# Spread rows of the split operands and an unrolled pipeline for linear attention, on one core

## The edit

The parts of q and k go to partitions 0, 4, 5 and 1 of every group of eight instead of to four runs of 16 neighbouring partitions; the peak rows are partitions 2 and 3, and the zeros that were written to partitions 64 to 127 are written to all 128. The contents and the number of copies stay. Linear attention is written out for all 8 pairs, with a position for each step of a pair on each engine, one pair every 23 positions. Its first normalisation and that of the router move from DVE to ACT (as scale and shift; DVE makes the shift), the bank of the context is now that of the heads' output, k and q are turned through one bank, and the router has a bank (`bank_r`) for logits and ranks. In both routed stages the scattered rows are waited for by those who need them, not by POOL after each pair.

```diff
--- before.py
+++ after.py
-SPLIT_ROWS = 4 * DH
+PART_STEP = P // DH
+PART_AT = (0, 4, 5, 1)
+PEAK_ROW = 2
...
                 sp.wait_ge(split_cleared, 1)
                 for buffer in range(RING):
-                    sp.dma_start(keep.split[1][SPLIT_ROWS:SPLIT_ROWS + 2, buffer, :, :].bitcast(F32),
+                    sp.dma_start(keep.split[1][PEAK_ROW:PEAK_ROW + 2, buffer, :, :].bitcast(F32),
                                  keep.ones[0:2 * HEADS * IMG_TILES, :]).then_inc(ones_here, 16)
                 sp.wait_ge(ones_here, 16 * RING)
...
                 for operand in keep.split:
                     for buffer in range(RING):
                         last = nc.scalar.activation(
-                            operand[SPLIT_ROWS:P, buffer, :, :].rearrange("p h n -> p (h n)")
+                            operand[:, buffer, :, :].rearrange("p h n -> p (h n)")
                             .rearrange("p (r n) -> p r n", n=P),
-                            keep.zero_row[SPLIT_ROWS:P, :].unsqueeze(1).to_broadcast([P - SPLIT_ROWS, HEADS * IMG_TILES, P]),
+                            keep.zero_row[:].unsqueeze(1).to_broadcast([P, HEADS * IMG_TILES, P]),
                             ACT.Copy)
                 last.then_inc(split_cleared, 1)
...
-                    for at in (2 * part + i if o == 0 else part + 2 * i for i in range(2)):
-                        sp.dma_start(split[o][at * DH:(at + 1) * DH, buffer, :, :].bitcast(F32),
+                    for block in (2 * part + i if o == 0 else part + 2 * i for i in range(2)):
+                        sp.dma_start(split[o][PART_AT[block]:P:PART_STEP, buffer, :, :].bitcast(F32),
                                      parts[o][part][:, p * PIXELS:(p + 1) * PIXELS].bitcast(F32))\
                             .then_inc(spread_here[o][part][p], 16)
...
                             router.invert(pool, q + 1)
                         for q in due(g, 65):
-                            router.scatter(pool, q + 1)
-                        for q in due(g, 73):
-                            router.free_rows(pool, 16 * router.segments * (q + 1))
+                            router.mark_rows(pool, q + 1)
+                            for j in range(PAIR_TILES):
+                                router.scatter(pool, q + 1, j)
+                if router:
+                    router.await_rows(pool, PAIRS)
...
+    SPAN = 23
...
-        bank_k, bank_q, bank_x, bank_v, bank_kT, bank_ctx, bank_o, bank_y = (
-            mem.bank(f"l_bank_{b}") for b in ("k", "q", "x", "v", "kT", "ctx", "o", "y"))
-        names = ("w_ready w_turned ln_var ln_rstd xh_ready xhT_ready xnT_ready k_ready q_ready v_ready "
-                 "k_peaked k_exped k_turned kT_ready q_lessened q_exped q_softened q_turned qT_ready v_copied "
-                 "context_made context_ready o_made oT_ready y_ready bias_added t_done")
-        s = {n: mem.sem(f"l_{n}") for n in names.split()}
-        link, link_norm, link_peak = Chain(mem, "l_dve"), Chain(mem, "l_norm"), Chain(mem, "l_peak")
-        apart, apart_pool = Apart(mem, "l_apart"), Apart(mem, "l_apart_pool")
+        bank_x, bank_k, bank_q, bank_v, bank_turned, bank_o, bank_y, bank_r = (
+            mem.bank(f"l_bank_{b}") for b in ("x", "k", "q", "v", "turned", "o", "y", "r"))
...
+        ticks = range(0, SPAN * PAIRS + 80)
+
+        def due(tick, offset):
+
+            q, rest = divmod(tick - offset, SPAN)
+            return (q,) if rest == 0 and 0 <= q < PAIRS else ()
...
-                def turn(t):
-                    if not t.last:
-                        add_bias(t.ahead)
-                    if t.has_after:
-                        invert(t.after)
-                    router.invert(pool, t.now)
-                    if not t.first:
-                        router.free_rows(pool, router.scatter(pool, t.behind))
...
+                for g in ticks:
+                    for q in due(g, 0):
+                        invert(q)
+                    for q in due(g, 8):
+                        add_bias(q)
+                        if q == 0:
+                            router.make_pads(pool)
+                    for q in due(g, 43):
+                        router.invert(pool, q + 1)
+                    for q in due(g, 68):
+                        router.mark_rows(pool, q + 1)
+                        router.scatter(pool, q + 1, 0)
+                    for q in due(g, 75):
+                        router.scatter(pool, q + 1, 1)
+                    for q in due(g, 76):
+                        router.scatter(pool, q + 1, 2)
+                    for q in due(g, 78):
+                        router.scatter(pool, q + 1, 3)
+                router.await_rows(pool, PAIRS)
...
+                def shift_in(q):
+                    dve.wait_ge(ln_rstd, q + 1)
+                    nc.vector.scalar_tensor_tensor(shift[q % 2][:], moments[:, :, 0], -1.0, rstd[q % 2][:], ALU.mult,
+                                                   ALU.mult).then_inc(shift_ready, 1)
...
-                def turn(t):
-                    if not t.last:
-                        norm(t.ahead)
-                    soften(t.now)
-                    if not t.first:
-                        router.norm(dve, t.behind)
-                    finish_context(t.now)
-                    if t.has_after:
-                        moments_of(t.after)
-                    if not t.last:
-                        peaks(t.ahead)
-                    if not t.first:
-                        router.choose(dve, t.behind, bank_x)
-                    add_out(t.now)
-                    if not t.first:
-                        router.rows_of(dve, t.behind, bank_x)
-                    dve.wait_ge(s["t_done"], t.now)
-                    router.moments_of(dve, t.now)
...
+                for g in ticks:
+                    for q in due(g, 0):
+                        stats_in(q)
+                    for q in due(g, 4):
+                        aggregate(q)
+                        if q == 0:
+                            place_weights()
+                    for q in due(g, 7):
+                        shift_in(q)
+                        if q == 0:
+                            router.set_up(dve)
+                    for q in due(g, 18):
+                        peak_k(q)
+                        peak_q(q)
+                    for q in due(g, 20):
+                        lessen_q(q)
+                    for q in due(g, 25):
+                        sum_q(q)
+                    for q in due(g, 28):
+                        invert_sums(q)
+                        soften_q(q)
+                        finish_context(q)
+                    for q in due(g, 36):
+                        add_out(q)
+                    for q in due(g, 40):
+                        dve.wait_ge(t_done, q + 1)
+                        router.stats_of(dve, q + 1, range(PAIR_TILES))
+                    for q in due(g, 42):
+                        router.aggregate(dve, q + 1)
+                    for q in due(g, 47):
+                        router.shift(dve, q + 1)
+                    for q in due(g, 55):
+                        router.choose_top(dve, q + 1, bank_r)
+                        router.choose_index(dve, q + 1)
+                    for q in due(g, 56):
+                        router.pick(dve, q + 1)
+                    for q in due(g, 60):
+                        router.place_rows(dve, q + 1, bank_r)
+                    for q in due(g, 66):
+                        router.send_rows(dve, q + 1, bank_r)
...
+                def norm(q):
+                    act.wait_ge(shift_ready, q + 1)
+                    if q > 0:
+                        act.wait_ge(xhT_ready, q)
+                    for j in range(PAIR_TILES):
+                        last = nc.scalar.activation(xh[:, j, :], keep.t[:, q * PAIR_TILES + j, :], ACT.Identity,
+                                                    bias=shift[q % 2][:, j:j + 1], scale=rstd[q % 2][:, j:j + 1])
+                    last.then_inc(xh_ready, 1)
...
+                for g in ticks:
+                    for q in due(g, 15):
+                        norm(q)
+                    for q in due(g, 19):
+                        channels(q)
+                        exp_k(q)
+                    for q in due(g, 21):
+                        copy_v(q)
+                    for q in due(g, 23):
+                        exp_q(q)
+                        keys_turned(q)
+                    for q in due(g, 32):
+                        queries_turned(q)
+                    for q in due(g, 41):
+                        copy_o(q)
+                    for q in due(g, 50):
+                        router.norm_tiles(act, q + 1, range(PAIR_TILES))
+                    for q in due(g, 51):
+                        router.channels(act, q + 1, bank_x)
+                    for q in due(g, 65):
+                        router.keep_rows(act, q + 1)
...
-                def turn(t):
```

(250 more changed lines are left out.)

170 lines of the change are left out of this document (68 added, 102 removed).

## The program it belongs to

```python
x = x + _L0_conv_ref(_gn(x), f1)                 # 3x3 separable filter
x = x + _L1_conv_ref(_gn(x), ...)                # LayerNorm, softmax attention, 8 heads of 16, LayerNorm
t = _to_tokens(x)                                # 4096 tokens x 128
t = t + _L2_attn_ref(_ln_t(t), Wqkv, Wout, bout) # linear attention
t = t + _L2_ffn_ref(_ln_t(t), ...)               # 8 experts, the best one of each token
t = t + _L3_attn_ref(_ln_t(t), ...)              # causal softmax attention
t = t + _L3_ffn_ref(_ln_t(t), ...)               # 16 experts, the best two of each token

def _L2_attn_ref(x, Wqkv, Wout, bout):
    qkv = einsum('bld,od->bol', x, Wqkv).reshape(B, 3, H, C, L)
    q, k, v = qkv[:, 0], qkv[:, 1], qkv[:, 2]
    k = softmax(k, axis=-1)                      # over the 256 tokens of an image
    q = softmax(q, axis=-2)                      # over the 16 channels of a head
    context = einsum('bhdn,bhen->bhde', k, v)
    out = einsum('bhde,bhdn->bhen', context, q).reshape(B, H * C, L)
    return einsum('bcl,dc->bld', out, Wout) + bout
```

## Where the time went without the edit

| | us |
|---|---|
| median of 3 runs (lowest to highest) | 1004.28 (1003.6 to 1008.66) |
| the profiled execution, its time / its span | 1000.99 / 999.1 |
| PE busy | 716.1 (72%) |
| DVE busy | 565.3 (57%) |
| ACT busy | 475.7 (48%) |
| POOL busy | 401.9 (40%) |

### Its profile

The page is one execution under the profiler, slowest core; times in us unless marked ns, Lnnn a source line. Parts: engine busy times, 40 slices in busy tenths (PEclk is TensorE's granted clock), DMA queues, the critical chain, the costliest instruction groups (busy, mean ns, idle before and its releaser), DMA issues. The chain is left out here.

```text
span 999.1 us, 19969 instructions
## 1 busy us (share of the span) xinstructions
PE 716.1 (72%) x5731; PEld 597.8 (60%) x5732; DVE 565.3 (57%) x1863; ACT 475.7 (48%) x1023; POOL 401.9 (40%) x527
## 2 busy tenths in 40 slices
PE   1445899998665757419992389999999515999923
PEld 0124667666454646319992267787787414999922
DVE  5935688776257776524552256677765441444417
ACT  3621576676523323116660134555556404888824
POOL 3043354420022534334663211134444561888834
PEclk9857999999868887659996579999999756999965
DMA  4019987785062000012214899988883031333217
GB/s 134 0 29 113 102 100 92 103 103 59 2 169 44 21 11 21 11 52 73 70 48 66 105 138 124 133 133 130 127 138 98 32 86 38 100 91 90 82 60 217
DMA packets 111941, 83.59 MB, mean 84 GB/s; under 512 B 23168, under 2 KB 106240, under 8 KB 111872
## 3 DMA queue, kind: packets, MB, share of 16 engines
q1 hardware_dynamic: 103232, 67.72, 42.4%
q0 software_dynamic: 6912, 14.22, 4.5%
q10 hardware_dynamic: 1728, 0.79, 0.3%
HBM read 28.61 MB, written 19.47 MB: 48 GB/s over the span
## 5 line engine op out<-in xcount | busy, mean ns | idle before, releaser
L936 ACT ACTIVATE a_probs<-a_keyed 128x512 f32<-128x512 f32 (+1 forms) x256 | 137.4, 542 | 140.1 <-PE a_keyed L1116 80.9
L1093 PE MATMUL a_score<-k_split,q_split 128*128 128x256 f32 (+1 forms) x512 | 146.3, 359 | 26.4 <-DMA k_split<-a_k_low 22.6
L2110 POOL DMA_INDIRECT m_y_rows<-m_b_y_now,m_b_answer_at x120 | 117.3, 977 | 59.3 <-issue 46.4
L1113 PE MATMUL a_keyed<-q_split,k_split 128*128 128x256 f32 (+1 forms) x512 | 123.9, 315 | 14.2 <-DMA q_split<-a_peak_parts 13.6
L2190 PE MATMUL m_b_h<-m_b_xT,m_b_w_now 128*128 128x128 f32 x960 | 131.6, 282 | 0.6 <-ACT m_b_w_now L2136 0.6
L1093 PEld LDWEIGHTS a_score<-k_split,q_split 128*128 128x128 f32 x512 | 93.8, 205 | 56.5 <-issue 45.8
L2190 PEld LDWEIGHTS m_b_h<-m_b_xT,m_b_w_now 128*128 128x128 f32 x960 | 121.2, 198 | 1.4 <-issue 1.4
L1751 POOL DMA_INDIRECT m_x_rows<-m_r_rows,m_r_row_to x96 | 95.2, 991 | 44.5 <-issue 25.4
L787 DVE TENSOR_REDUCE a_chunk_peak<-a_score 128x3 f32<-128x384 f32 x128 | 71.0, 555 | 59.7 <-PE a_score L1097 58.1
L787 DVE TENSOR_REDUCE a_peak<-a_score 128x2 f32<-128x512 f32 x128 | 86.2, 685 | 30.7 <-PE a_score L1093 30.2
L1113 PEld LDWEIGHTS a_keyed<-q_split,k_split 128*128 128x128 f32 x512 | 91.9, 198 | 19.0 <-DMA q_split<-a_peak_parts 15.6
(11 more groups left out here) (279 smaller groups left out, 1448.4 us busy)
## 6 DMA issues: line engine op xcount, KB each, us to landing
q_split<-a_q_high SPq DMA_DIRECT2D x64, 128.0 KB, 3.8
k_split<-a_k_high SPq DMA_DIRECT2D x64, 128.0 KB, 4.9
q_split<-a_q_low SPq DMA_DIRECT2D x64, 128.0 KB, 5.8
k_split<-a_k_low SPq DMA_DIRECT2D x64, 128.0 KB, 6.3
m_b_x_now<-m_x_rows SPq DMA_DIRECT2D x120, 64.5 KB
m_found<-m_y_rows SPq DMA_DIRECT2D x8, 512.0 KB
xin<-in_x SPq DMA_DIRECT2D x4, 512.0 KB
m_w_in<-in_L_ffn_W SPq DMA_DIRECT2D x1, 2048.0 KB
```

What stands on the lines that cost most here:

```text
L936: nc.scalar.activation(probs[:, n % HEADS, 0:width], keyed_bank[n % 2][:, 0:width], ACT.Exp, scale=DH ** -0.5).then_inc(probs_ready, 1)
L1093: last = nc.tensor.matmul(bank[:, start:stop], split[0][:, buffer, h, tile * P:(tile + 1) * P], split[1][:, buffer, h, 0:keys], start=True ...
L1113: last = nc.tensor.matmul(cols, split[1][:, buffer, h, k * P:(k + 1) * P], split[0][:, buffer, h, after:PIXELS], start=True, stop=not causal)
L2110: pool.indirect_dma_start(out=y_rows, out_offset=bass.IndirectOffsetOnAxis(ap=answer_at[i][:], axis=0), in_=y_now[i][:], in_offset=None)\
```

## On the chip

Change in run time: -5.1%.

| | before | after |
|---|---|---|
| median of 4 runs (lowest to highest), us | 1003.94 (1002.23 to 1008.66) | 954.13 (950.28 to 955.74) |
| ratio to before, 95% interval | | 0.9493 (0.9461 to 0.9525) |
| the profiled execution: its time / its span, us | 1000.99 / 999.1 | 952.58 / 950.8 |

A forecast was written before the change was run, and what follows sets the result against it. Chained waits between engines were taken to bound linear attention, and copies filling the DMA engines the softmax attentions. Gains of 26 and 25 us sum to 51: 1004 to 953 us, range 925 to 978.

The forecast's parts named there:

- 25 us in the softmax attentions by faster copies: Softmax attentions: halving the time of the copies of parts gives 9, 8 and 8 us, together 25 us.
- 26 us in linear attention by a shorter interval between pairs: Linear attention: a pair takes 12.7 us instead of 16.4, 3.7 less, over 7 intervals 26 us.
- For the two starts: First products of both softmax stages, which waited 22.6 us for copies: halving the copies gives 9 us.
- For the fill of the second images: Softmax attentions, while the second images are filled: halving the copies gives 8 us.
- For the peak rows: Softmax attentions, later products waiting some 15.6 us for peak rows queued behind copies: halving the copies gives 8 us.
- 1.3 us of waits: Linear attention: some 1.3 us of waits stay beside PE's 11.4 us, so a pair takes 12.7 us.
- chained waits, not a full engine: Linear attention before the change: no engine is full, chained waits between engines bound the 16.4 us between pairs.
- the term that I put first: Linear attention: 8 passes a pair move from DVE to ACT; DVE falls from 12.1 to about 9.4 us.
- The wider zeros: Zeros written to the split operands: as many passes of as many columns, so no term in the sum.
- The feared case: Copies stay at 109 GB/s and a linear attention pair takes 17.2 us: about 1010 us; chance of slower 0.03.

## Afterwards

### Why the prediction was right, and which step was off

The forecast was 953 us, from two gains: 25 us in the softmax attentions by faster copies, 26 us in linear attention by a shorter interval between pairs. Measured were 954.13 us, a ratio of 0.9493 (0.9461 to 0.9525). Both gains came, but that the sum is within 2 us is partly luck: the first was some 3 us larger than forecast and the second 4 to 5 us smaller (22 us by the ratios, 20.8 by the traces).

**The main cause is the copies of q and k parts into SBUF.** Each copy of 128 KB wrote 16 neighbouring partitions, and these copies together moved 109 GB/s at a DMA share of 1.16 while PE waited. Spread over every eighth partition, the same copies run at 200 GB/s with a DMA share of 0.75. With the places changed alone the kernel's ratio was 0.9714 (0.9680 to 0.9748): 28 us of the 50, with an interval of 25 to 32. The forecast had three terms here. For the two starts it gave 9 us, and the first scores came 9.5 us earlier in the two stages; the products' wait for copies fell from 22.6 to 13.7 us. For the fill of the second images it gave 8 us with no measured wait behind them, and the traces show 6.7. For the peak rows it gave 8, half of a wait of 15.6 us; but the small copies had been queued behind the large ones, and with faster large copies the wait all but went, to 1.4 us. After the second images 11.3 us were won.

**It is not how wide a copy is spread.** On every second partition, 16 over 32 instead of over 128, the copies again moved 201 GB/s. In both layouts none of a copy's partitions are neighbours. The Trainium skill, SBUF — State Buffer, section "Door 1: The DMA port swizzle", gives 16 ports by bits of the partition number and 27.2 GB/s for each. By it 16 neighbours reach 4 ports, an estimate of 109 GB/s, and every second or every eighth partition reaches 8, an estimate of 218 GB/s. The traces agree at 4 ports, with 109 GB/s, and come within a tenth at 8, with 201 and 200. No run parted the number of ports reached from the gaps between the partitions alone, so the first stays argued.

**Linear attention: the gain came, 4 to 5 us smaller than forecast, and its reason was partly wrong.** The forecast interval was 12.7 us; it fell from 16.4 to 13.7, which is 19 us over seven intervals, not 26. The stage with its experts gained 20.8 us in the traces. I had left PE 1.3 us of waits in an interval of 12.7; in one of 13.7 it was busy 10.9 and idle 2.8, most of this before the products of the context (1.7 us, with no releaser named) and for the exponentials of k from ACT (0.9). That chained waits, not a full engine, held the pairs apart was right: with both normalisations put back on DVE, which was then busy 11.92 of 13.9 us, the ratio stayed at 0.9501 (0.9455 to 0.9547). So the term that I put first, DVE's load falling from 12.1 to 9.4 us by eight passes moved to ACT, was no cause. (It fell to 10.5 only.) DVE was not the bound before, and its relief bought nothing that can be measured.

**The order in several queues at once is a lever there.** In the loop PE stood up to 4.7 us a turn for normalised tokens, which DVE wrote only at the top of the next turn. Moving this one step a turn earlier on DVE gave nothing (0.9985, 0.9962 to 1.0007): DVE then stood up to 4.0 us for an inverse deviation from POOL, behind scatters, the wait for their landing and a bias. Moving POOL's steps too shortened the interval to 15.0 us and the kernel to a ratio of 0.9854 (0.9808 to 0.9900). Writing the loop out in its old order gave only 0.9965 (0.9942 to 0.9987). The last 1.3 us of the interval were not parted between the other orders, the writing out and the PSUM banks.

**The wider zeros cost next to nothing, as forecast.** The passes over 2048 columns of ACT ahead of the first attention, on 64 partitions before and on 128 after:

```profile
L370 ACT ACTIVATE q_split<-zero_row x4: 1889/1890/1907, 36.6 to 42.0; 64x2048 fp32r<-64x2048 f32 x4
...
L302 ACT ACTIVATE q_split<-zero_row x4: 1907/1910/1912, 36.0 to 41.4; 128x2048 fp32r<-128x2048 f32 x4
```

There are eight such passes, 0.02 us longer each at most.

**The feared case did not come.** It was that pieces of 1 KB stay at 109 GB/s, and that engines stand behind one another in the written order so that a pair takes 17.2 us. The pieces carried 200 GB/s, and a pair took 13.7 us.

### What to carry to other kernels

When DMA engines show a full share at half the rate that another copy in the same trace reaches, look at which partitions a copy touches before counting its bytes: a stride in the destination nearly doubled the rate here with the same bytes and copies, and the small copies queued behind gained the most. Where no engine is full and pairs still leave slowly, follow each wait to the queue of the engine that releases it, and move the step in every queue of that chain; one step moved in one queue only carried the wait elsewhere here. Work taken from an engine that is not the bound was worth nothing by itself. When two errors of a sum cancel, as some 3 and 4 to 5 us did, the total says little about either term: run one half of the change alone.

### What the runs showed of the hardware

- PE's clock rose in linear attention. The mean granted clock in a steady stretch went from 0.80 to 0.87 of 2.4 GHz, and PE's busy time for a pair fell from 11.4 to 10.9 us with the same products. The transposes of the normalised tokens took a median of 421 ns before, each group after a wait of up to 4.7 us, and 273 ns after; those of the router's tokens went the other way, from 273 to 421. How much of the shorter interval this gave was not tried.
- Copies of 8 KB landed in a median of 4.9 us before and 1.9 us after, though they were written as before, one partition each. It is not their new place: with the large copies on every second partition and the small ones back on partitions 64 and 65 they landed in 1.9 us too.
- The rate did not hang on the span of a copy: 16 partitions over 32 and 16 over 128 both moved 200 to 201 GB/s, 16 neighbours 109.
